# Four graph layers in one kernel: layer 0's quartered convolution given up, its norm folded into layer 1's projection, inputs laid out before the launch, query and key splits made by pairs of graphs

## The chip, the cores and the metric

The kernel runs on one core of a Trainium2 chip. The metric is the device time of one launch, in microseconds (us); lower is better. What Python does with the arrays before and after the launch is outside it. The engines are called PE (TensorE), DVE (VectorE), ACT (ScalarE), POOL (GpSimd) and SP (the queue that issues most DMAs).

## The reference, cut to what matters

64 graphs of 128 nodes with 128 features, all in float32. Four layers, each with a residual and a layer norm:

```
h  = relu(bn1(conv1(x^T)));  h = bn2(conv2(h))          # conv2: 17 taps over the nodes
x_conv = relu(h + x^T)^T
s = x @ w_se.T + b_se;  A = exp(-dist(s)) * adj
x_nmp = A @ relu(x @ w_msg.T + b_msg)
gi = [x_conv, x_nmp] @ w_ih.T + b_ih;  gh = x @ w_hh.T + b_hh
r, z = sigmoid(gi_r + gh_r), sigmoid(gi_z + gh_z);  n = tanh(gi_n + r*gh_n)
x = layernorm(x + (1-z)*n + z*x)                                    # layer 0

h = x @ W (4 heads);  e = leaky(e_i + e_j) masked by adj
x = layernorm(x + softmax(e) @ h)                                   # layer 1

q, k, v = x@Wq+bq, x@Wk+bk, x@Wv+bv (8 heads of 16)
p = softmax(masked(q k^T / 4));  x = layernorm(x + (p v)@Wo + bo)   # layer 2

h = x@W.T+b;  att = sigmoid(s1_i + s2_j + att_b) * adj * masks, rows normed
x = layernorm(x + att @ h * mask)                                   # layer 3
```

## The kernel before

A *quad* is four graphs, so that a tile of a quad is 128x512 numbers, one bank of PSUM. There are 16 quads. The work is a software pipeline written out by hand: `ORDERS` gives each engine a list of pieces, each with the number of quads by which it lags (`("l0_project", 1)` at step t works on quad t-1), and `run` walks the list step by step. Each engine executes its list strictly in order; semaphores hold a piece until its inputs are there. So in a step one quad is in layer 0, one in layer 1, and others in layers 2 and 3, and their pieces are interleaved on each engine.

Names used later. Layer 0: `l0_transposes` turns the loaded x and adj with PE transposes (L543) into banks A and B, from where ACT copies `x0T` (L918) and DVE `adjT` (L1196). `l0_project` (L598, L600) is the first matmul on a quad: the places where L598 starts mark the steps. `l0_sum` (L633) is one part of the 17-tap convolution, 9 matmuls of 256 columns. `l0_conv` (L658) is the rest: the nodes are split into even and odd ones, POOL makes differences `hd` (L509, L510) and from these the differences of differences `dd` (L516, L518), and PE runs 26 matmuls of 128 columns. DVE puts the parts together in `l0_xc` (two instructions L1230 and one L1233). The gates follow (L664 to L682), then DVE's `l0_u` (L1247) and `l0_y` (L1252 to L1258), which gives `yT`, the sum before the norm, features on partitions. `l0_close` turns it back with PE (bank C), DVE takes the statistics (L1164, L1169), POOL the root (L481, L483), and DVE's `l0_apply` (L1175) writes the normed `x1`.

Layer 1: `l1_transposes` turns `x1` again (PE, bank D), ACT copies `x1T` (L966), `l1_values` multiplies with `w1e` (L701), ACT copies `h1e` (L970, two instructions of 272 columns). Then come scores, softmax and output for each graph. The norm gives `x2`.

Layer 2: `l2_project` (L759, L760, L762) makes q, k and v. q and k are split into three bf16 pieces each (ACT L1042, POOL L497, ACT L1047, POOL L502), one instruction for all four graphs of a side. SP stores the pieces to DRAM, a DMA per side (L404), and fetches them back in another arrangement in two halves of two graphs (L388, 6 DMAs a half, `l2_fetch`). A half overwrites the stack of the quad before it, so it waits until that quad's `l2_weights` are through with it. `l2_maximum` (L782, L784, eight jobs of two banks F and G, each reduced by DVE L1290) and later `l2_weights` (L804, L806) both use the stacks.

Ahead of the first quad stands a preparation: 36 loads of weights and vectors, PE transposes of all weights, copies to SBUF, and a chain of small DVE instructions that ends at L1155 before PE may go on to quad 0.

## Time and profile before

| | |
|---|---|
| median of 3 runs | 1025.37 us (1023.94 to 1028.61) |
| profiled execution | 1020.12 us, span 1018.2 us |
| busy PE, DVE, ACT, POOL | 85%, 63%, 58%, 29% of the span |
| DMA | 59.16 MB, mean 58 GB/s |

The page divides the span into 40 slices of 25.5 us. PE's digits are 3 and 8 in the first two, 8 or 9 from the third to the 33rd, and 7 to 2 at the end. Busy shares are of the union of an engine's instructions. A PE row's duration is the time until its results are out, so rows in a sequence overlap: what an instruction costs the engine is the distance from its start to the next one's start. A float32 matmul shows as two instructions, a float32 transpose as one.

### The profile page before, as it was taken

The page shows a single profiled execution, that of the slowest core. Times are in us where ns is not written, and L with a number is a line of the kernel's source. Part 1 is how long each engine was busy: PE and PEld are TensorE (multiplying, and loading weights), DVE is VectorE, ACT ScalarE, POOL GpSimd, SP SyncE. Part 2 cuts the span into 40 slices and gives each one's busy share as a digit, 9 for nine tenths or more (in the row PEclk, how much of TensorE's full clock was granted, in tenths as well). Part 3 has the DMA queues.
Part 4 walks back from the last instruction along what each step waited for, and adds up shares of the span by engine and source line. Part 5 has one row for each costly group of instructions (what it writes and reads, how often), then busy time and mean ns, then how long its engine had stood idle before and what let it go on. Part 6 is the DMA issues. An engine that isn't in the chain of part 4 may idle for free.

```text
span 1018.2 us, 19426 instructions
## 1 busy us (share of the span) xinstructions
PE 866.4 (85%) x6774; PEld 616.4 (61%) x6774; DVE 640.8 (63%) x1936; ACT 594.9 (58%) x1625; POOL 291.6 (29%) x367
## 2 busy tenths in 40 slices
PE   3878889989898989898999999898989897766442
PEld 3645647576666767675757676666767675544232
DVE  3243455464958586777777685859595766755544
ACT  2245656666666766766767676766667665743221
POOL 5120413050515142332424140505151421331010
PEclk8999898999999999999999999999999998888685
DMA  4000021112121212122221221121212021212100
GB/s 123 21 22 1 24 87 50 60 61 64 59 69 58 81 57 74 65 64 67 62 68 61 67 66 55 48 79 58 81 57 84 34 69 49 60 57 84 45 11 21
DMA packets 63239, 59.16 MB, mean 58 GB/s; under 512 B 5250, under 2 KB 55639, under 8 KB 62967
## 3 DMA queue, kind: packets, MB, share of 16 engines
q1 hardware_dynamic: 62358, 57.26, 17.6%
q8 instruction: 54, 0.88, 0.4%
q0 software_dynamic: 304, 0.66, 0.3%
q14 instruction: 43, 0.34, 0.1%
q10 hardware_dynamic: 480, 0.01, 0.0%
HBM read 40.74 MB, written 17.17 MB: 57 GB/s over the span
## 4 chain that ended last, share of the span: by engine, by line
PE 60%; DVE 23%; issue 7%; ACT 3%; POOL 2%; DMA 2%; SPq 1%; DVEq 0%; POOLq 0%; ACTq 0%
PE bankC L658 6%; PE bankB L633 4%; PE bankA L658 4%; DVE x L1175 3%; DVE stats L1164 2%; PE bankH L818 2%; PE bankD L543 2%; PE bankI L871 2%; PE bankB L612 2%; PE bankF L759 2%; PE bankH L543 2%; POOL rstd L483 2%; PE bankA L681 2%; PE bankG L760 2%; PE bankF L804 2%
## 5 line engine op out<-in xcount | busy, mean ns | idle before, releaser
L481 POOL TENSOR_SCALAR ve<-mv 128x4 f32<-128x4 f32 x64 | 20.6, 321 | 497.4 <-DVE mv L1169 496.2
L994 ACT ACTIVATE p<-zl,nm 128x128 f32<-128x128 f32 x244 | 94.6, 396 | 24.5 <-DVE nm L1268 24.4
L984 ACT ACTIVATE zl<-bankD,h1e 128x128 f32<-128x128 f32 x244 | 69.4, 368 | 35.1 <-PE bankD L725 32.5
L658 PE MATMUL bankC<-dd,w2T 128*128 128x128 f32 x544 | 78.3, 279 | 0.0
L633 PE MATMUL bankB<-h,tap2T 128*128 128x256 f32 x256 | 77.0, 399 | 0.7 <-ACT ea L936 0.7
L658 PEld LDWEIGHTS bankC<-dd,w2T 128*128 128x128 f32 x544 | 69.1, 189 | 4.1 <-issue 3.0
L483 POOL TENSOR_TENSOR rstd<-ve,half 128x4 f32<-128x4 f32 x64 | 68.3, 1067 | 5.3
L502 POOL TENSOR_TENSOR pieces<-rest,pieces 128x512 bf16<-128x512 f32 x32 | 36.4, 1158 | 80.7 <-ACT pieces L1047 80.7
L1290 DVE TENSOR_REDUCE nm<-bankF 128x4 f32<-128x512 f32 x64 | 44.0, 687 | 20.8 <-PE bankF L784 19.3
L1268 DVE TENSOR_REDUCE nm<-zl 128x4 f32<-128x512 f32 x61 | 41.5, 680 | 20.3 <-ACT zl L984 20.2
L994 ACT ACTIVATION_READ_ACCUMULATOR p<-zl,nm 128x1 f32 x244 | 47.5, 195 | 0.0
L1290 DVE TENSOR_REDUCE nm<-bankG 128x4 f32<-128x512 f32 x64 | 43.8, 685 | 3.7 <-PE bankG L784 3.7
L497 POOL TENSOR_TENSOR rest<-qf,pieces 128x512 f32<-128x512 f32 x32 | 40.4, 1282 | 15.1 <-ACT pieces L1042 15.1
L1239 DVE TENSOR_SCALAR r1T<-rT 128x512 f32<-128x512 f32 x16 | 6.8, 427 | 58.1 <-ACT rT L951 58.1
L1069 ACT ACTIVATE o2T<-bankH 128x128 f32<-128x128 f32 x61 | 16.9, 278 | 43.7 <-PE bankH L543 42.2
L525 POOL TENSOR_TENSOR aT<-ea,adjT 128x512 f32<-128x512 f32 x16 | 20.3, 1269 | 77.1 <-ACT ea L936 77.1
L633 PEld LDWEIGHTS bankB<-h,tap2T 128*128 128x128 f32 x256 | 40.7, 190 | 2.3 <-ACT ea L936 0.9
L1164 DVE BATCH_NORM_STATS2 stats<-y 128x6 f32<-128x128 f32 x192 | 41.6, 279 | 0.6
L1299 DVE RECIPROCAL rc<-bankH 128x8 f32<-128x8 f32 x61 | 12.5, 205 | 46.0 <-PE bankH L543 45.9
L782 PE MATMUL bankF<-mask,ident 128*128 128x512 bf16 x64 | 24.9, 388 | 18.4 <-DVE nm L1290 9.7
L871 PE MATMUL bankI<-h3x,w2raw 128*128 128x129 f32 x128 | 25.4, 330 | 17.7 <-DVE y L1359 9.6
L1001 ACT ACTIVATE p1T<-bankD 128x512 f32<-128x512 f32 x61 | 35.8, 587 | 7.3 <-PE bankD L543 7.3
(353 smaller groups left out, 2478.0 us busy)
## 6 DMA issues: line engine op xcount, KB each, us to landing
turn_qk<-pieces SPq DMA_DIRECT2D x32, 384.0 KB, 3.1
kst<-turn_qk SPq DMA_DIRECT2D x64, 192.0 KB
qst<-turn_qk SPq DMA_DIRECT2D x64, 192.0 KB
x<-in_x SPq DMA_DIRECT2D x16, 256.0 KB, 3.0
adj<-in_adj SPq DMA_DIRECT2D x16, 256.0 KB, 3.4
out<-res SPq DMA_DIRECT2D x16, 256.0 KB, 3.6
kst<-turn_qk SPq DMA_DIRECT2D x32, 64.0 KB
qst<-turn_qk SPq DMA_DIRECT2D x32, 64.0 KB
```

Source lines behind the costliest of these rows:

```text
L483: g_.tensor_tensor(rstd[i][:, :], ve[i][:, :], half[:, :], ALU.pow).then_inc(rstd_r[i], 1)
L497: g_.tensor_tensor(rest[:, side, :, :], qf[:, side, :, :], pieces3[:, side, 0, :, :], ALU.subtract).then_inc(S["rest_r"], 1)
L502: g_.tensor_tensor(pieces3[:, side, 2, :, :], rest[:, side, :, :], pieces3[:, side, 1, :, :], ALU.subtract).then_inc(S["part2_r"], 1)
L543: return nc.tensor.transpose(o, i, ident[0:size, 0:size])
L633: last = mm(both, weights, h1[:, 1, :, j:j + HALF], start=j == 0, stop=j == PAIRS)
L658: last = mm(dst, weights, moving, start=b == 0, stop=b == last_b)
L871: last = mm(u3[:, g, :], att3[:, 2 * pair + g, :], h3x[:, 2 * pair + g, :], start=True, stop=True)
L984: last = a_(zls[lane(q, g)][:, h, :], bank1(q, g)[:, h, :], ACT.Prelu, bias=e1[:, g, h:h + 1], alpha=SLOPE)
L994: last = a_(p1s[lane(q, g)][:, h, :], zls[lane(q, g)][:, h, :], ACT.Exp, bias=nm1[:, g, h:h + 1], accum_out=den1[:, g, h:h + 1])
L1164: last = v.bn_stats(stats[i][:, g, :], src[:, g, :])
L1268: v.tensor_reduce(nm1[:, g, :], zls[lane(q, g)][:, :, :], AX.X, ALU.max, negate=True).then_inc(S["nm1_r"], 1)
L1290: v.tensor_reduce(nm2[:, H2 * (g // 2) + 4 * i:H2 * (g // 2) + 4 * i + 4, g % 2], (bF, bG)[i][:, :, :], AX.X, ALU.max, negate=True).then_i ...
```

## The change

It is a larger rework that touches these places:

- **Layout.** x and adj come into the kernel with features (or neighbours) on partitions, each load with 2 KB contiguous per partition. x goes straight into `x0T`, now two quads deep, adj straight into the `adjT` ring, now 7 quads. The PE transposes of `l0_transposes`, ACT's copy and DVE's copy of adj are gone; DVE's mask is made from `adjT`. Where the mask was the moving operand of PE it is now the stationary one, and the other way round.
- **Preparation.** All weights come ready-made in five tensors (`early`, `ident`, `taps`, `gates`, `late`). What is left to compute is hung into the first quad's pieces (`taps_once`, `first_layer_once`, `weights_once`, `third_layer_once`). PE waits only for `early`, `ident` and x before its first matmul.
- **Convolution.** `dd` is gone. `l0_conv` is 17 matmuls of 256 columns, `l0_xc` one DVE instruction.
- **Folded norm.** `w1e` is centred once by its column means. `l1_values` multiplies `yT` itself with it, and ACT's copy to `h1e` scales by `rstd` (four instructions of 136 columns). `l1_transposes` and the `x1T` copy are gone. `x1` is still made, for the residual.
- **Pairs.** Each piece of the split covers both sides (q and k) of two graphs, and a store holds one half, so that a fetch needs only its own half stored.
- **Orders.** `ORDERS` is another table on every engine. The lags between the layers are the same.

```diff
-    "PE": [ ("l2_weights", 5, 0, 0), ("l0_conv", 2, 17), ("l2_weights", 5, 0, 1), ("l1_turn", 3, 1), ...
+    "PE": [ ("l2_weights", 5, 2, 0), ("l0_conv", 2, 12), ("l2_weights", 5, 2, 1), ("l1_logits", 3, 3), ...
-    "SP": [ ("l0_transposes", 0), ("l2_fetch", 4, 1), ("l2_rows", 4), ("l2_parts", 3), ("l3_close", 7), ("l2_fetch", 3, 0) ],
+    "SP": [ ("l0_transposes", 1), ("l2_fetch", 5, 1), ("l2_rows", 5), ("l2_parts", 4), ("l3_close", 8), ("l2_fetch", 4, 0) ],
...
             def l0_transposes(q):          # SP
-                if later(q):
-                    sp.wait_ge(S["x0T_ps"], nth(q, 1, 0))
-                    sp.wait_ge(S["adj0T_ps"], nth(q, 1, 0))
-                    sp.wait_ge(S["mask_r"], nth(q, 1, 0))
-                sp.dma_start(x0[:, :, :], quad_of("x", q * QUAD)).then_inc(S["x0_in"], 16)
-                sp.dma_start(adj0[:, :, :], quad_of("adj", q * QUAD)).then_inc(S["adj0_in"], 16)
+                if q >= 2:
+                    sp.wait_ge(S["y0_r"], nth(q - 2, 1, 1))
+                sp.dma_start(x0(q), ins["x"][:, q * QUAD:q * QUAD + QUAD, :]).then_inc(...)
+                if q >= RING:
+                    sp.wait_ge(S["att3_r"], nth(q - RING, 1, 1))
+                sp.dma_start(adjT[:, place(q):place(q, QUAD), :], ins["adj"][...]).then_inc(...)
...
             def l2_parts(q):               # SP
-                for side in range(2):
-                    sp.wait_ge(S["part2_r"], nth(q, 2, side + 1))
-                    sp.dma_start(turn_qk[side]..., pieces3[:, side, :, :, :]...).then_inc(S["turn_w"], 16)
+                for r in range(2):
+                    if later(q):
+                        sp.wait_ge(S[f"stack{r}_in"], nth(q, 16 * STACK_LOADS, 0))
+                    sp.wait_ge(S["part2_r"], nth(q, 2, r + 1))
+                    sp.dma_start(turn_qk[:, :, r, :, :]..., pieces3[:, :, :, 2 * r:2 * r + 2, :]...).then_inc(S[f"turn{r}_w"], 16)
...
             def l0_messages(q):            # POOL
...
-                for f in range(2):
-                    g_.tensor_tensor(dd[:, f, :, :, 0:L]..., halves[:, :, f:f + L, 0], halves[:, :, 0:L, 1], ALU.subtract)
-                g_.tensor_tensor(dd[:, 0, 0, :, L:L + 1], ...)
...
-            def l0_transposes(q):          # PE
-                transposes(bA, x0).then_inc(S["x0T_ps"], 1)
-                transposes(bB, adj0).then_inc(S["adj0T_ps"], 1)
...
             def l0_conv(q, k):             # PE
-                if kind == "sum":
-                    weights = tap4T[:, b, s, :] if b < PAIRS // 2 else w2T[:, TAPS - 1, :]
-                    moving = hd[...][:, :, b:b + QUARTER, 1]
-                else:
-                    moving = dd[:, f, s, :, b:b + QUARTER]
-                last = mm(dst, weights, moving, start=b == 0, stop=b == last_b)
+                if k <= PAIRS:
+                    last = mm(even, w2T[:, 2 * k, :], hd[:, 0, :, k:k + HALF], start=k == 0, stop=k == PAIRS)
+                else:
+                    last = mm(odd, w2T[:, 2 * j + 1, :], hd[:, 1, :, j:j + HALF], start=j == 0, stop=j == PAIRS - 1)
...
-            def l1_transposes(q):          # PE
-                pe.wait_ge(S["x1_r"], nth(q, QUAD, QUAD))
-                transposes(bD, x1).then_inc(S["x1T_ps"], 1)
             def l1_values(q, r):
                 if r == 0:
-                    pe.wait_ge(S["x1T_r"], nth(q, 1, 1))
+                    pe.wait_ge(S["centre_d"], 1)
+                    pe.wait_ge(S["y0_r"], nth(q, 1, 1))
...
-                    last = mm(he1[:, g, :], x1T[:, 2 * r + g, :], w1e[:, :], start=True, stop=True)
+                    last = mm(he1[:, g, :], yT[:, 2 * r + g, :], w1e[:, :], start=True, stop=True)
...
             def l1_h(q, r):                # ACT
-                a_(h1e[:, 2 * r:2 * r + 2, :], he1[:, :, :], ACT.Copy).then_inc(S["h1x_r"], 1)
+                act.wait_ge(rstd_r[0], nth(q, 1, 1))
+                for g in range(2):
+                    last = a_(h1e[:, 2 * r + g, :], he1[:, g, :], ACT.Copy, scale=rstd[0][:, 2 * r + g:2 * r + g + 1])
+                last.then_inc(S["h1x_r"], 1)
```

Two places show how the instructions move. First PE, from the transposes of `yT` (the close of a quad's layer 0) on. Before:

```order
L543 MATMUL bankC<-ident,yT 128x128 x4
L598 MATMUL bankA<-x0T,w2T 128x512
L600 MATMUL bankB<-x0T,wseT 128x512
L543 MATMUL bankI<-ident,e 128x128 x4
L543 MATMUL bankH<-ident,u2s 128x128 x2
L605 MATMUL bankA<-w2T,x0T 128x128 x4
L543 MATMUL bankH<-ident,o 128x128
L543 MATMUL bankD<-ident,x 128x128 x4
L834 MATMUL bankH<-wo,o2T 128x128 x4
L701 MATMUL bankD<-w1e,x1T 128x136 x4
L543 MATMUL bankH<-ident,x 128x128 x4
L612 MATMUL bankB<-sbm,sa 128x128 x4
```

Here and below the same place in the changed kernel:

```order
L505 MATMUL bankC<-ident,yT 128x128 x4
L534 MATMUL bankA<-x0T,early 128x512
L537 MATMUL bankB<-x0T,early 128x512
L781 MATMUL bankI<-late,x3T 128x130 x2
L505 MATMUL bankH<-ident,u2s 128x128 x2
L505 MATMUL bankH<-ident,o 128x128
L542 MATMUL bankA<-early,x0T 128x128 x4
L762 MATMUL bankH<-late,o2T 128x128 x4
L627 MATMUL bankD<-late,yT 128x136 x2
L549 MATMUL bankB<-sbm,sa 128x128 x4
L505 MATMUL bankI<-ident,e 128x128 x4
L627 MATMUL bankD<-late,yT 128x136 x2
```

The transposes `bankD<-ident,x` of the normed `x1` are gone, the layer 1 projection reads `yT` and comes in two parts around the distances (`sbm,sa`), and the transposes of `x2` (`bankH<-ident,x`) have moved behind these rows, between convolution matmuls.

Second DVE, the instructions between the residual of layer 1 and the normed `x2`. Before:

```order
L1322 COPY e<-bankI 128x4
L1323 TENSOR_TENSOR hb<-bankI,bcast 128x256
L1272 RECIPROCAL rc<-den 128x16
L1275 TENSOR_TENSOR o<-bankD,rc 128x512
L1278 TENSOR_TENSOR y<-o,x 128x512
L1299 RECIPROCAL rc<-bankH 128x8
L1301 TENSOR_TENSOR o<-bankH,rc 128x128
L1175 TENSOR_SCALAR x<-bankC,mv,rstd 128x128 x4
L1164 BN_STATS stats<-y 128x6 x4
L1169 BN_AGGR mv<-stats 128x2 x4
L1330 SCALAR_TENSOR_TENSOR w2raw<-bankI,c,e 128x512
L1306 TENSOR_TENSOR y<-bankH,x2d 128x512
```

The same engine and place in the changed kernel, from the residual on:

```order
L1155 TENSOR_TENSOR y<-o,x 128x512
L1176 RECIPROCAL rc<-bankH 128x8
L1178 TENSOR_TENSOR o<-bankH,rc 128x128
L1056 TENSOR_SCALAR x<-bankC,mv,rstd 128x128 x4
L1045 BN_STATS stats<-y 128x6 x4
L1050 BN_AGGR mv<-stats 128x2 x4
L1081 TENSOR_SCALAR sbm<-sa 3x512
L1082 TENSOR_SCALAR sbm<-sa 3x512
L1199 COPY e<-bankI 128x4
L1200 TENSOR_TENSOR hb<-bankI,late 128x256
L1183 TENSOR_TENSOR y<-bankH,x2d 128x512
L1056 TENSOR_SCALAR x<-y,mv,rstd 128x128 x4
```

The two `sbm` instructions, for which layer 0's distances wait, now stand ahead of the normed `x2`, and layer 3's `l3_logits` (`<-bankI,c,e`) has moved behind it.

## Rows read from the trace of the kernel before

**Rows 1.** Page, part 1: engine, busy us (share of the span), instructions.
```profile
PE 866.4 (85%) x6774; PEld 616.4 (61%) x6774; DVE 640.8 (63%) x1936; ACT 594.9 (58%) x1625; POOL 291.6 (29%) x367
```
**Rows 2.** Timeline of PE: start us, us, instruction; first matmul of quads 0, 1, 4, 15.
```profile
25.84 2.08 PE L598 MATMUL bankA<-x0T,w2T 128*128 128x512 f32 x2
...
59.57 1.92 PE L598 MATMUL bankA<-x0T,w2T 128*128 128x512 f32 x2
...
201.59 1.02 PE L598 MATMUL bankA<-x0T,w2T 128*128 128x512 f32 x2
...
796.01 1.02 PE L598 MATMUL bankA<-x0T,w2T 128*128 128x512 f32 x2
```
**Rows 3.** Issues by line: KB each, median us to landing.
```profile
x<-in_x SPq DMA_DIRECT2D x16, 256.0 KB, 3.0
```
**Rows 4.** Chain of waits, start: start us, us, what.
```profile
4.36 5.15 DMA maskraw<-in_nodemask
```
**Rows 5.** Timeline of PE, a steady step: conv pieces, `l0_sum`, transposes, and their next rows.
```profile
435.87 1.09 PE L633 MATMUL bankB<-h,tap2T 128*128 128x256 f32 x4
436.79 0.38 PE L723 MATMUL bankD<-mask,ident 128*128 128x512 bf16 x1
...
444.83 1.06 PE L658 MATMUL bankC<-dd,w2T 128*128 128x128 f32 x8
445.73 0.38 PE L723 MATMUL bankD<-mask,ident 128*128 128x512 bf16 x1
...
467.29 0.63 PE L543 MATMUL bankA<-ident,x 128*128 128x128 f32 x4
467.75 0.60 PE L543 MATMUL bankB<-ident,adj 128*128 128x128 f32 x4
```
**Rows 6.** Timeline of PE, same step: places where it waits, [idle before <-releaser].
```profile
427.99 1.02 PE L759 MATMUL bankF<-x2T,wq 128*128 128x512 f32 x2
...
438.40 0.39 PE L782 MATMUL bankF<-mask,ident 128*128 128x512 bf16 x1 [0.51 <-DVE nm L1290]
...
465.32 1.02 PE L682 MATMUL bankA<-xcT,gateT 128*128 128x512 f32 x2
...
475.25 0.33 PE L543 MATMUL bankH<-ident,o 128*128 128x128 f32 x1 [0.24 <-DVE o L1301]
476.53 0.66 PE L543 MATMUL bankD<-ident,x 128*128 128x128 f32 x4 [0.95 <-DVE x L1175]
```
**Rows 7.** Timeline of DVE, same step.
```profile
466.45 0.69 DVE L1247 SCALAR_TENSOR_TENSOR uT<-tT,bankA 128x512 f32<-128x512 f32 x1 [2.77 <-PE bankA L682]
...
469.86 0.69 DVE L1258 SCALAR_TENSOR_TENSOR yT<-tT,r1T 128x512 f32<-128x512 f32 x1
470.47 0.68 DVE L1196 COPY adjT<-bankB 128x512 f32<-128x512 f32 x1
...
475.11 1.36 DVE L1175 TENSOR_SCALAR x<-bankC,mv,rstd 128x128 f32<-128x128 f32 x4
...
479.14 1.11 DVE L1175 TENSOR_SCALAR x<-y,mv,rstd 128x128 f32<-128x128 f32 x4 [0.24 <-POOL rstd L483]
```
**Rows 8.** Timeline of ACT, same step.
```profile
478.64 0.40 ACT L970 ACTIVATE h1e<-bankD 128x272 f32<-128x272 f32 x1 [0.82 <-PE bankD L701]
```
**Rows 9.** Timelines of POOL and DVE, same step.
```profile
433.87 2.73 POOL L497 TENSOR_TENSOR rest<-qf,pieces 128x512 f32<-128x512 f32 x2
...
434.37 1.21 DVE L1339 SCALAR_TENSOR_TENSOR th<-th,w2raw 128x512 f32<-128x512 f32 x1
```
**Rows 10.** Chain of waits, end: the last quad's fetch, and L1339 with POOL idle.
```profile
939.07 14.25 DMA qst<-turn_qk
...
1004.56 0.70 DVE th L1339
```
**Rows 11.** Timeline of SP's queue: second half of a fetch, steady step, first of 6 issues.
```profile
472.62 0.70 SPq L388 DMA_DIRECT2D kst<-turn_qk  x1
```
**Rows 12.** Waits of all engines: us in total, times, longest us.
```profile
PE bankF L782 <- DMA qst<-turn_qk: 8.5, 2, 7.5
```

More of the change, by code:

```diff
@@ L55 @@
 LAYERS = 4
-RING = 6
+RING = 7
 Q_PARTS = (0, 0, 0, 1, 1, 1, 2)
@@ L543, in transpose @@
                 return nc.tensor.transpose(o, i, ident[0:size, 0:size])
-            pe.wait_ge(S["pool_c"], EARLY_C)
-            pe.wait_ge(S["w_in"], 16 * 8)
-            for b in range(4):
-                for k in range(4):
-                    last = transpose(bank[b][:, k, :], w2raw[:, :, 4 * b + k])
-                last.then_inc(S["prep_ps"], 1)
-            transpose(bF[:, 0, :], w2raw[:, :, 16])
-            for k in range(3):
-                last = transpose(bF[:, k + 1, :], raw[:, k, :])
@@ L555, in _ @@
-            last.then_inc(S["prep_ps"], 1)
-            gates = [wihraw[:, c, b, :] for c in range(3) for b in range(2)] + [whhraw[:, c, :] for c in range(3)]
-            for b in range(2):
-                for k in range(4):
-                    last = transpose(bank[5 + b][:, k, :], gates[4 * b + k])
-                last.then_inc(S["prep_ps"], 1)
-            transpose(bI[:, 0, :], gates[8])
-            nc.tensor.transpose(bI[:, 1, 0:GRAPHS], maskraw[:, :], ident[0:GRAPHS, 0:GRAPHS])
-            pe.wait_ge(S["col_in"], 16 * 19)
@@ L604, in l0_messages @@
                 for g in graphs:
-                    last = mm(bA[:, g, :], x0T[:, g, :], w2T[:, 18, :], start=True, stop=True)
+                    last = mm(bA[:, g, :], x0(q)[:, g, :], early[:, column(EARLY, "msg")], start=True, stop=True)
                 last.then_inc(S["msg_ps"], 1)
@@ L1402, with get, wide, heads_last @@
     from concourse.bass_utils import run_bass_kernel_spmd
+    def get(name):
+        return np.asarray(inputs[name])
+    def wide(name):
+        return np.broadcast_to(get(name).reshape(1, -1), (128, get(name).size))
+    def heads_last(a):
+        return a.reshape(*a.shape[:-1], H2, D2).swapaxes(-1, -2).reshape(a.shape)
+    gnn, gates = "L0_gnn_", []
+    vectors = [get(gnn + n) for n in ("bn1_g", "bn1_b", "bn1_m", "bn1_v", "bn2_g", "bn2_b", "bn2_m", "bn2_v")]
+    vectors += list(get(gnn + "b_ih").reshape(3, 128)) + list(get(gnn + "b_hh").reshape(3, 128))
@@ new lines @@
+    vectors += [heads_last(get("L2_gnn_bq")), heads_last(get("L2_gnn_bk")), get("L2_gnn_bv"), get("L3_gnn_b"), get("L3_gnn_a1"), get("L3_gnn_a2")]
+    w_se, b_se = np.zeros((128, 128), np.float32), np.zeros((128, 1), np.float32)
+    for at in (0, 32):
+        w_se[:, at:at + 3] = get(gnn + "w_se").T
+        b_se[at:at + 3, 0] = get(gnn + "b_se")
+    early = dict(vectors=np.stack(vectors, 1), b_se=b_se, w_se=w_se, b_msg=wide(gnn + "b_msg"),
+                 conv1=get(gnn + "conv1_w")[:, :, 0].T, msg=get(gnn + "w_msg").T)
@@ new lines @@
+    late = dict(W1=np.pad(get("L1_gnn_W"), ((0, 0), (0, 2 * H1))), Wq=heads_last(get("L2_gnn_Wq")), Wk=heads_last(get("L2_gnn_Wk")),
+                Wv=get("L2_gnn_Wv"), Wo=get("L2_gnn_Wo"), a=wide("L1_gnn_a"), bo=wide("L2_gnn_bo"), b3=wide("L3_gnn_b"),
+                W3T=np.pad(get("L3_gnn_W").T, ((0, 0), (0, 2))), W3=get("L3_gnn_W"), att_b=wide("L3_gnn_att_b"), nodes=get("nodemask").T)
+    for c in range(3):
+        gates += [get(gnn + "w_ih")[128 * c:128 * c + 128, 128 * b:128 * b + 128].T for b in range(2)]
@@ L1404 @@
+    for c in range(3):
+        gates.append(get(gnn + "w_hh")[128 * c:128 * c + 128].T)
+    laid = dict(x=get("x").transpose(2, 0, 1), adj=get("adj").transpose(2, 0, 1), taps=get(gnn + "conv2_w").transpose(1, 2, 0),
+                gates=np.stack(gates, 1), ident=np.eye(128, dtype=np.float32), early=np.concatenate([early[n] for n in EARLY], 1), late=np.concatenate([late[n] for n in LATE], 1))
     nc = bacc.Bacc("TRN2", target_bir_lowering=False, num_devices=1)
     arrays, ins = {}, {}
-    for name in INS:
-        a = np.ascontiguousarray(inputs[name])
-        if a.ndim == 0:
-            a = a.reshape(1)
+    for name, a in laid.items():
+        a = np.ascontiguousarray(a)
```

430 lines of the change are left out of this document (174 added, 256 removed), and 77 rows, old and new, of the table ORDERS.

## The prediction, made before the changed kernel was run

> **What bounds the kernel now.** I read the page first: PE is busy 85% of the span, no other engine over 63% [rows 1]. So the question is where PE does not work. The slices say that it is low at the two ends, and the timeline of PE gives the steps [rows 2]. Quad 0 starts its first layer 0 matmul at 25.84, quad 1 at 59.57, quad 4 at 201.59, quad 15 at 796.01. The span thus has four parts: 25.8 us before any quad; 175.8 for four steps of filling; eleven steady steps of (796.01 - 201.59)/11 = 54.04; and 222.2 from quad 15's first matmul to the end.
>
> Inside a steady step I walked PE's timeline and took each instruction's distance to its successor. From the end of the last gate matmul (G = 465.32 + 0.86, the two instructions at 0.43) to the first query projection (427.99 + one period of 54.15 at this place = 482.14) are 15.96 us [rows 6]. The work in it, 23 groups at their distances (0.44 for four transposes [rows 5], 0.9 for four 128-column matmuls, 0.86 for 512 columns), sums to 11.2. So PE stands still for about 4.8 there, and 0.5 more waiting for a maximum [rows 6]: 5.3 of 54.04. The rows show only part as idle, since an engine that issues late still shows the previous result in flight. What it waits for is DVE, which from `uT` at 466.45 on runs nearly without a gap: `yT` done about 470.5, adj copied, statistics, layer 1's residual, `x1` from 475.11, `x2` from 479.14 [rows 7]. PE's own order waits behind `o`, `x`, `x`.
>
> **Start.** What goes is the wait for 2.2 MB of weights (the last needed lands at 4.36 + 5.15 = 9.51 [rows 4]), the transposes and DVE's chain. In the changed kernel the first matmul needs `early` (258 KB), the identity (64 KB) and x (256 KB), the first loads on their queues. A load of 256 KB lands 3.0 after its issue [rows 3]; issued at about 1 and 1.5 and sharing the engines I put the start at 4.8. Bounds: 3.8 (one load's landing) and 9.5 (the landing of rows 4, were the loads behind them to hold them up). Gain 25.84 - 4.8 = 21.0. The small DVE and POOL chain for scale and shift runs beside the first matmul of 2.08 [rows 2]. `taps` (1.1 MB) comes third after x and adj; at the rate of before (2.2 MB by 9.5) it is there when `l0_sum` wants it, some 8 after the start, but `tap2T` is made by DVE after the messages: 0.4 of waiting. The rest of the weights (1.3 MB) has 10 us more.
>
> **Convolution.** Four 128-column pieces take 445.73 - 444.83 = 0.90, two of 256 columns 436.79 - 435.87 = 0.92 with a change to bf16 and back [rows 5]; in a run of them 0.43 each (0.86 per 512 columns [rows 6]). The 26 pieces of a step, in ten runs, sum to 6.4. 17 pieces of 256 columns: 17 x 0.43 = 7.3 plus the same 0.5 for the changes = 7.8. PE gains 1.4 of work per step. That is the part that speaks against the change. If each came alone at 0.49 it would be 1.9, and in one run 0.9. On the other side `l0_xc` is one DVE instruction instead of three: 0.9 shorter on the way to the gates, and the table gives gate r only 1.9 of PE work behind the last piece, about what the shorter way takes (0.25 + 0.75 + 0.72 + hops). No gain and no loss. POOL's `dd` goes and had slack.
>
> **Transposes.** Twelve per step go from PE (x, adj, `x1`), 467.75 - 467.29 = 0.46 for four with a small delay, 0.44 without [rows 5]: 1.3 of work. ACT's two copies go too. By the Trainium skill (TensorE: Matmul & The Clock Gate, Terms) a float32 load and matmul have a transpose mode that is 4 times faster; against the 0.225 of a 128-column matmul that is 0.056 each and 0.7 for twelve, where the trace has 0.11 each, a factor of 2. By the page the forecast below would be 7 us higher. The trace's own distance is used.
>
> So PE's work per step is unchanged: 48.7 (54.04 - 5.3) + 1.4 - 1.3 = 48.8.
>
> **Stalls after.** I laid the new orders of PE and DVE on the durations of before, from G. `yT` is done at G + 4.4 as before (`u`, tanh, four DVE instructions). PE has 3.3 of work till then: 1.1 stalled. Transposes and two projections to 6.6, layer 3's second half and `u2s` to 7.3. Now `o` of graph 3: DVE reaches it after mask, statistics and layer 1's residual; before, `x1` followed it at y + 4.6 [rows 7], now without the adj copy (0.6) at y + 4.0, so 8.4, and PE stalls 1.3. Messages, `l2_close` and the first `l1_values` to 11.0. The distances need `sbm`: `x1` 1.3, statistics 1.2, `sbm` 0.85 after 8.4 give 11.8, so 0.9 stalled. ACT's copy with the scale needs POOL's root, done at about 7.7, earlier than its matmul: no wait. Distances, layer 3's transposes, second `l1_values`, a convolution sum to 14.1. `x2` is done at 13.9: no stall, where before PE waited for it. Two more sums cover ACT's copy `x2T`, and the projection starts at 15.5. Stalls 3.4 (rounded; 12.0 of work). After it eight maxima are spaced by sums and logits so that each reduction of 0.65 is over before its bank is wanted, and `l3_weights` stands behind all of them: 0 instead of 0.5. Together 3.4 against 5.3.
>
> ACT's `h1e`: four instructions for two, at most 0.40 each as the wider ones [rows 8], hence at most 0.8 more on an engine that loses two copies of 0.6: nothing.
>
> DVE's L1339 takes 1.21 while POOL's `rest` of 2.73 runs and 0.70 with POOL idle [rows 9, 10]: the two slow each other. In the new table it stands some 6 after that place, so it probably gets its 0.5 back, with slack on PE's side. The GPSIMD Engine Reference of the Trainium skill (the table of the engine's properties) names SBUF interfaces that GpSimd shares with VectorE, with contention for instructions with two SBUF inputs; the trace agrees.
>
> **Period.** 48.8 + 3.4 = 52.2, that is 1.8 less. Bounds: 48.8 (no stall) and 54.1 (stalls move to another wait). I take my own laying out. Eleven steps: -20.
>
> **Filling.** Step 0: +1.4 for the convolution, -0.9 for `l0_xc`, +0.4 for taps: +0.9. Steps 1 to 3 have few quads and longer waits on the way from layer 0 to layer 1, from which the `x1` transposes, the `x1T` copy and, for layer 1's matmuls, the norm itself drop out: -2, -3 and -2. Together -6.
>
> **End.** The step of quad 15 -2, its layer 1 and 2 entry -2, the pairs -2: for the last quad nothing covers the way through the split, and half a split and half a store come before the first fetch. But the 14.25 at 939.07 [rows 10] starts only when the stack is free and is queue time of twelve loads: it stays. Together -6. In steady steps the pairs give nothing: PE waited for a fetch twice in the whole run [rows 12].
>
> **Sum** against the profiled execution: 1020.1 - 21 - 6 - 20 - 6 = 967. The median of the runs was 5.3 above the profiled one; I carry that over: 972.
>
> **Rivals.**
> *The stalls stay.* DVE's chain from `uT` to the maxima loses only 0.6 + 0.9, and something that I took as covered (ACT between exponentials and copies, `o2T`) is late instead. Period 54.0. For it: PE's 5.3 are spread over many small waits. Against: `x2` and the maxima are really relieved. Time 972 + 20 + 5 (two fill steps and the end's step) = 997.
> *The table packs better than I see.* Stalls of 1.4 instead of 3.4, if layer 1's early projection lets DVE run ahead: 972 - 11 x 2 = 950.
> *Slower: the second half's fetch.* SP issues x and adj ahead of it [rows 11] and x now waits for `y0_r`. The half starts at 472.6, takes about 14 [rows 10], so lands near 487; PE wants it near 488.6 (434.50 plus a period). The maxima come earlier now, and adj waits for `att3_r` of seven quads before. Each microsecond past that margin is one per step; it turns the forecast of -53 into a loss from 4.5 per step late, and at 6 gives 972 + 12 x 6 = 1044. Against it: `yT` is done before the mask was, so the issue comes 1 to 2 earlier, the ring holds an att3 from long ago, DMA is a fifth busy.
> *Not what it says.* The pairs might not shorten anything, since the stack's release holds the fetch: +2, inside the forecast.
>
> **How the numbers follow.** Forecast 0.53, its own range 960 to 984. Stalls stay 0.24 (988 to 1004). Better packed 0.18 (940 to 960). Slower 0.04; about 0.01 for no change. The range 948 to 998 leaves out a part of each side. Half a percent, 5 us, is about what a measurement here can tell from no change. The 21 of the start lie in every case but the slower one and are larger than that; hence faster 0.95, same 0.02, slower 0.03.
>
> **What would show it.** First matmul of quad 0 at 4 to 6; over 9 says that the loads hold each other up. Distance of these matmuls in steady steps 51.5 to 53; at 54 the second case is true. PE's idle time before `bankH<-ident,x` gone, still there before `o` and the distances. Convolution pieces 0.43 apart. No row of PE waiting for `qst<-turn_qk` in steady steps. The stretch from quad 15's first matmul to the end near 216. Wrong would be a period over 54, or a start over 10.

## The result, and the profile after

The changed kernel takes 981.96 us (four runs, 981.36 to 982.35), the kernel before 1024.65 (1022.84 to 1028.61): a ratio of 0.958, 95% interval 0.955 to 0.961. The profiled execution took 981.89, its span is 980.2. Faster, as forecast, and inside the range, but 10 us above the forecast of 972.

Of the page of the kernel after, first the busy row that answers [rows 1], then the granted TensorE clock in 40 slices of 24.5 us, then the load of x (KB each, us to landing), which answers [rows 3]:

```profile
PE 852.7 (87%) x6264; PEld 589.2 (60%) x6264; DVE 600.1 (61%) x1873; ACT 576.0 (59%) x1617; POOL 253.7 (26%) x308
...
PEclk9999989999999999999999999999999998868575
...
x0T<-in_x SPq DMA_DIRECT2D x16, 256.0 KB, 2.8
```

PE does 510 instructions fewer in 14 us less. The clock is whole in the middle and falls in the last seven slices, from 808 us on; the end of quad 15's first step and the drain (the steps that no new quad enters) lie there.

PE's timeline of the kernel after, the first layer 0 matmul of quads 0, 1, 4 and 15 (these answer [rows 2]):

```profile
4.85 2.05 PE L534 MATMUL bankA<-x0T,early 128*128 128x512 f32 x2 [4.85 <-DMA x0T<-in_x]
...
44.09 1.90 PE L534 MATMUL bankA<-x0T,early 128*128 128x512 f32 x2
```

Quad 4 starts at 183.95 and quad 15 at 759.48. (In the other new kernels below the first matmul lies at 4.41 to 5.24.) The stretches are, of one profiled execution each:

| stretch | before | after | difference | forecast |
|---|---|---|---|---|
| up to quad 0's first matmul | 25.84 | 4.85 | -21.0 | -21.0 |
| step 0 | 33.73 | 39.24 | +5.5 | +0.9 |
| steps 1 to 3 | 142.02 | 139.86 | -2.2 | -7 |
| eleven steady steps | 54.04 each | 52.32 each | -18.9 | -20 |
| from quad 15's first matmul to the end | 222.2 | 220.7 | -1.5 | -6 |

The sum is -38, where -53 was forecast. The execution profiled before (1020.1) lay below the runs around it and the one profiled after did not, so the 5.3 that the forecast carried over were not there in the new kernel; without them it would have been 967, and the four terms at fault (4.6, 4.8, 1.1 and 4.5) make up the 15 between.

One profiled execution is not exact to a microsecond at the two ends: in six kernels of the next section that keep the end and its order (all but for something small in each step, in the first step or in the pairs), the stretch from quad 15's first matmul on takes 215.4 to 219.5 and steps 1 to 3 take 138.3 to 140.1. So the 220.7 above is a long one. Steady steps that nothing changes repeat to 0.02.

### The profile page after: what moved, and what is told of

Same layout as the page of the kernel before. It is cut to its first block, busy times and chain, and to the rows that moved or that the text cites. A ratio compares the mean times of both kernels' runs of the same rounds, so it can differ in the third digit from the quotient of the medians.

```text
span 980.2 us, 18323 instructions
## 1 busy us (share of the span) xinstructions
PE 852.7 (87%) x6264; PEld 589.2 (60%) x6264; DVE 600.1 (61%) x1873; ACT 576.0 (59%) x1617; POOL 253.7 (26%) x308
## 4 chain that ended last, share of the span: by engine, by line
PE 71%; DVE 17%; issue 5%; ACT 4%; DMA 2%; SPq 1%; POOL 0%; DVEq 0%; POOLq 0%; ACTq 0%
PE bankC L580 7%; PE bankB L569 7%; PE bankC L583 6%; PE bankH L746 3%; DVE stats L1045 3%; PE bankH L505 3%; PE bankI L801 2%; PE bankD L505 2%; PE bankB L549 2%; DVE x L1056 2%; PE bankF L732 2%; PE bankA L594 2%; PE bankG L732 2%; PE bankI L505 2%; PE bankF L734 2%
## 5 line engine op out<-in xcount | busy, mean ns | idle before, releaser
L450 POOL TENSOR_SCALAR ve<-mv 128x4 f32<-128x4 f32 x64 | 15.7, 245 | 530.2 <-DVE mv L1050 530.2
L580 PE MATMUL bankC<-hd,w2T 128*128 128x256 f32 x288 | 82.4, 393 | 0.0
L569 PE MATMUL bankB<-h,tap2T 128*128 128x256 f32 x256 | 77.0, 408 | 2.0 <-ACT ea L839 2.0
L583 PE MATMUL bankC<-hd,w2T 128*128 128x256 f32 x256 | 69.0, 386 | 0.0
L580 PEld LDWEIGHTS bankC<-hd,w2T 128*128 128x128 f32 x288 | 47.5, 189 | 7.6 <-issue 3.0
L569 PEld LDWEIGHTS bankB<-h,tap2T 128*128 128x128 f32 x256 | 44.7, 198 | 7.4 <-issue 1.9
L583 PEld LDWEIGHTS bankC<-hd,w2T 128*128 128x128 f32 x256 | 44.2, 189 | 4.6 <-issue 0.4
L466 POOL TENSOR_TENSOR rest<-qf,pieces 128x512 f32<-128x512 f32 x32 | 36.4, 1156 | 29.4 <-ACT pieces L946 29.4
L801 PE MATMUL bankI<-h3x,loan 128*128 128x129 f32 x128 | 25.0, 326 | 20.3 <-DVE loan L1218 12.2
L505 PE MATMUL bankH<-ident,o 128*128 128x128 f32 x61 | 18.7, 307 | 25.0 <-DVE o L1178 25.0
L969 ACT ACTIVATE u2s<-bankH 128x256 f32<-128x256 f32 x61 | 23.4, 383 | 28.7 <-PE bankH L746 28.7
```

The costliest lines, as they stand in the source:

```text
L505: return nc.tensor.transpose(o, i, ident[0:size, 0:size])
L569: last = mm(both, weights, h1[:, 1, :, j:j + HALF], start=j == 0, stop=j == PAIRS)
L580: last = mm(even, w2T[:, 2 * k, :], hd[:, 0, :, k:k + HALF], start=k == 0, stop=k == PAIRS)
L583: last = mm(odd, w2T[:, 2 * j + 1, :], hd[:, 1, :, j:j + HALF], start=j == 0, stop=j == PAIRS - 1)
L801: last = mm(u3[:, g, :], att3[:, 2 * pair + g, :], h3x[:, 2 * pair + g, :], start=True, stop=True)
```

## What was tested

Two theories stood. One: the forecast's steps are right in the steady part, and what is missing lies in step 0 and at the end, in things that hide behind each other (table load, fills, clock). The rival: TensorE's clock alone is the missing part, in step 0 as at the end. All differences of the middle are given as the period, the distance of two quads' first layer 0 matmuls. Where nothing else is said it is the mean of the eleven steady steps: 52.32 in the kernel after, where most single steps take 52.34.

### The transposes put back

```diff
+                transposes(bA, x0(q))      # ahead of L534, and so for bB and bD
```

> The changed kernel with twelve transposes per quad put back on TensorE at the places where they stood before (four into bank A ahead of the first projection, four into bank B ahead of the second, four into bank D ahead of layer 1's projection); their results are overwritten, nothing waits for them and the copies of before are not put back. Theory: a steady step is TensorE's work plus its waits. Twelve transposes are 12 x 0.11 = 1.3 of work. The eight ahead of the projections (0.9) stand behind the wait for yT and ahead of the waits for o and sbm, so they fill standing time: the waits were 1.3 and 0.9 after the change. Then the step grows by 0 to 0.4 and the kernel by 0 to 7, to 982 to 989. Rival (TensorE-bound, every bit of work counts): 1.3 x 15 = 20, to 1002. By the skill's factor of 4 (0.056 each) the rival would give 10.

Measured: 982.21 (981.09 to 985.35), period 52.67. Twelve transposes of 0.11 are 1.3 us of work a step and cost 0.35. The timeline of PE in this kernel shows where the rest went:

```profile
503.93 0.33 PE L505 MATMUL bankH<-ident,o 128*128 128x128 f32 x1 [0.63 <-DVE o L1181]
...
507.23 1.13 PE L551 MATMUL bankB<-sbm,sa 67*128 67x128 f32 x8 [0.29 <-DVE sbm L1085]
```

In the kernel after the same two waits are 1.12 and 0.72 (below): 0.9 of the 1.3 only filled them. The theory holds; taking work off PE there is worth 0.35 a step, not 1.3. The period's 3.9 do not show in the total: the end took 215.7 in the execution profiled here, for 220.7.

### The convolution in 26 pieces of 128 columns

The sums are not the convolution here: each of 26 products goes to its own quarter, so the output is another.

```diff
-                    last = mm(even, w2T[:, 2 * k, :], hd[:, 0, :, k:k + HALF], ...)
+                for p in range(26 * k // TAPS, 26 * (k + 1) // TAPS):
+                    last = mm(dst, w2T[:, p % TAPS, :], hd[:, m // 2, :, p - first:p - first + HALF // 2], ...)
```

> The changed kernel with the 17 convolution matmuls of 256 columns replaced by 26 of 128 columns, as many as before the change, in the same 17 places of the order; what they multiply is not the convolution, so the output is not the reference's, and the differences of differences that they would need are not made. Theory: the wider pieces cost 1.4 per step and stand in the stretch where TensorE has no waits, so the step shrinks by 1.2 to 1.4, 16 steps: 959 to 963. Rival: less work there lets the ScalarE chain (exponentials, copies) show through as new waits, and less than half comes out: 972 to 982.

Measured: 962.71 (960.01 to 965.69), ratio 0.940 (0.935 to 0.945), period 51.12: -1.20. Both waits stay at 1.12 and 0.72. The theory holds: the wider convolution is a loss of 1.2 a step that the change pays, and this work, between waits, counts nearly in full.

### The folded norm undone

```diff
-                    last = mm(he1[:, g, :], yT[:, 2 * r + g, :], w1e[:, :], ...)
+                    transposes(bD, x1).then_inc(S["x1T_ps"], 1)
+                    last = mm(he1[:, g, :], x1T[:, 2 * r + g, :], w1e[:, :], ...)
```

> The changed kernel with the folded norm undone: layer 1's projection waits for the normed x1, TensorE turns it (4 transposes), ScalarE copies it, and h1e is copied unscaled in two instructions; the order tables stay. Theory: x1 is ready 0.8 before TensorE comes to the projection, so the wait for it costs nothing, but the transposes (0.44) and the way through the copy (0.2 + 0.6 + 0.1) put 1.3 into the in-order TensorE queue, partly ahead of the wait for sbm (0.9), which swallows as much: the step grows by 0.4 to 0.7, the kernel by 6 to 12, to 988 to 994. Rival (the folding is what shortened the step by most of its 1.7): 1.3 to 1.7 per step, 1002 to 1008.

Measured: 982.7 (981.61 to 984.29), period 52.75, step 1 at 41.81 for 41.02. So the fold is worth 0.43 a step (as expected) and 0.8 in step 1. The total missed (988 to 994 was expected): the eleven steps are 4.7 longer, but this execution's end took 217.1 us for 220.7 and its steps 1 to 3 together 138.6 for 139.9, both within the spread named above. PE waits 0.69 for ACT's `x1T` in place of 0.72 for `sbm`:

```profile
452.89 0.73 PE L630 MATMUL bankD<-late,x1T 128*128 128x136 f32 x4 [0.69 <-ACT x1T L873]
```

### The old orders with the new code

The tables are those of the kernel before, with the pieces that no longer exist taken out: the transposes and the convolution's pieces 17 to 25, so that half of layer 2's weights stand without one between them.

Against the kernel before:

```diff
-        ("l2_weights", 5, 2, 0), ("l0_conv", 2, 18), ("l0_conv", 2, 19), ("l0_conv", 2, 20), ("l2_weights", 5, 2, 1),
+        ("l2_weights", 5, 2, 0), ("l2_weights", 5, 2, 1),
```

> The code of the changed kernel with the order tables of the kernel before (minus the pieces that no longer exist: the two transposes and nine of the 26 convolution pieces). It tells how much of the gain is the code and how much the order. Theory (the gain of 1.9 in waits per step came from the new order on VectorE: sbm and the residual's place, layer 3's weights behind the maxima): with the old order the step has the work of 48.8, the waits lose the adj copy only, 0.6 to 1: 53.2 to 53.8, and the kernel is at 997 to 1006. Rival (code alone, any order does): 980 to 986.

Measured: 1058.07 (1057.75 to 1060.7), ratio 1.033 (1.029 to 1.037), slower than before. Both expectations fell. The steps alternate, 59.1 to 59.4 and 57.02. PE's timeline, the step that starts at 424.11:

```profile
428.88 1.16 PE L764 MATMUL bankH<-late,o2T 128*128 128x128 f32 x8 [0.37 <-ACT o2T L975]
...
431.23 0.73 PE L629 MATMUL bankD<-late,yT 128*128 128x136 f32 x4 [0.73 <-ACT h1e L873]
433.23 0.86 PE L507 MATMUL bankH<-ident,x 128*128 128x128 f32 x4 [1.27 <-DVE x L1058]
434.10 2.04 PE L551 MATMUL bankB<-sbm,sa 67*128 67x128 f32 x8
435.93 1.91 PE L689 MATMUL bankF<-x2T,late 128*128 128x512 f32 x2
437.64 1.92 PE L690 MATMUL bankG<-x2T,late 128*128 128x512 f32 x2
```

After the third wait the projections start 1.71 apart; at the full rate they are 0.86 apart. The granted clock of this step is 0.94, of the next 1.00, with the same three waits in it.

### The same with five matmuls ahead of the wait for x

```diff
+                    for i in range(5):
+                        nc.tensor.matmul(bH[:, i % QUAD, :], mean[:, :], mean[:, :], ...)
                 pe.wait_ge(S["x2_r"], nth(q, QUAD, QUAD))
```

> The changed kernel under the old order of pieces, which took 1058 us with a period of 58.0, with five matmuls of a constant (0.22 us each) ahead of TensorE's wait for x of layer 2 in each quad. Theory (some 3 us of each of its steps are lost because the clock falls at that wait of 1.27 us and the matmuls behind it run at 1.2 GHz): they run at 2.4 GHz again, period 54.5 to 55.5, 1015 to 1030. Rival (the clock falls for what TensorE does over a longer stretch, or the step is set by another engine): period over 57, above 1050.

Measured: 1043.51 (1042.17 to 1047.79), ratio to before 1.020 (1.017 to 1.023), the steady steps 57.02 but for the first of them (55.31), clock 1.00. The theory's mechanism is shown, its period of 54.5 to 55.5 is not: the fall of the clock costs 2.2 in every second step, 14.6 in all. The rival's period (over 57) was met, its total (above 1050) was not. The other 4.7 of each step (57.02 against 52.32) lie in the order of the pieces, the places left empty among them; the runs do not part these two. So the new code needs its new tables, and the forecast had no term for that: it laid out the new order only.

### Matmuls ahead of the first projection

```diff
+            pe.wait_ge(S["pool_c"], 2)
+            for i in range(8):
+                nc.tensor.matmul(bC[:, i % QUAD, :], mean[:, :], mean[:, :], ...)
             pe.wait_ge(S["w_in"], 16)
```

> The changed kernel with eight matmuls of fp32, 128x128, on a constant, on TensorE before its first wait for a transfer; nothing reads them. Theory (TensorE's granted clock is what the first quad lost: the projection and the first distances ran at half clock until about 18 us, when TensorE came out of long waits): the matmuls raise the clock ahead of the projection, so L537 and L542 take 0.9 and 1.1 in place of 1.9 and 2.07, and the second quad's projection starts 2 to 4 us earlier: 978 to 980. Rival (step 0 is as long as its chain of loads, ScalarE and VectorE, and the clock only fills the gaps): within 1 us of 982.

Measured: 980.45 (979.75 to 980.66). The projections run at the full rate (1.06 and 1.02), yet step 0 is 38.74, only 0.5 shorter, where 2 to 4 were expected. The total lies 1.5 below 982, between the two expectations. PE waits 3.12 for `sbm` here, whose first copy took 2.09 on DVE, and behind this wait it is back at half the rate. PE's timeline of this kernel:

```profile
12.69 2.05 PE L552 MATMUL bankB<-sbm,sa 67*128 67x128 f32 x8 [3.12 <-DVE sbm L1085]
...
15.52 4.67 PE L572 MATMUL bankB<-h,tap2T 128*128 128x256 f32 x14 [0.78 <-ACT ea L842]
```

So the faster projections only lengthen the wait behind them, as the rival says. It is no test of the clock in the whole step, since the clock did not stay up.

### The table early, `kst` filled late

```diff
+            a_(sc[:, 14:15], half[:, 0:1], ACT.Relu)     # ACT, ahead of its first wait for PE
-            const(g_.memset(kst[:, :, :, :, :], 1.0))    # POOL's preparation
+                if q == 0:                               # behind aT in l0_distances
+                    const(g_.memset(kst[:, :, :, :, :], 1.0))
```

> The changed kernel with two things out of the first quad's way: ScalarE loads its function table ahead of its first wait for TensorE (1.28 us at 7.00 in the changed kernel), and GpSimd fills kst (3.51 us at 8.27) after its part of the first distances in place of before. Theory (both lie on the first quad's path): -1.3 for the table and -0.8 for the copy of sbm, which took 1.34 beside that fill and 0.54 in the kernel before: 979.5 to 980.5. Rival (another wait, for the load of adj or the clock, ends later): within 0.7 us of 982.

Measured: 976.4 (974.02 to 977.73), ratio to before 0.955 (0.951 to 0.959), with the kernel of the last experiment below the fastest here that computes everything. Step 0 takes 34.94 in place of 39.24: -4.3, twice what was expected. The chain of waits of the kernel after, from the first projection (start us, us, what):

```profile
4.85 2.06 PE bankA L534 x2
...
7.00 1.28 ACT L825
8.30 1.24 ACT h L825
...
10.00 0.69 ACT sa L833
...
10.71 1.34 DVE sbm L1081
...
12.08 0.91 DVE sbm L1082
...
13.12 2.06 PE bankB L549 x8
...
15.95 5.37 PE bankB L569 x14
```

and of the kernel with table and fill moved:

```profile
4.41 2.05 PE bankA L536 x2
...
8.21 0.68 ACT sa L836
8.91 0.69 ACT sa L837
9.62 0.41 DVE sbm L1085
10.07 0.42 DVE sbm L1086
...
12.86 3.31 PE bankB L571 x14
```

The table load (1.28) is gone from the chain. `sbm` takes 0.41 + 0.42 for 1.34 + 0.91: in the kernel after the first copy stood beside the fill of `kst` (GpSimd, 8.27 to 11.78), the second beside `hd` (11.86 to 12.69), and here GpSimd is idle at both. What stood between the first projection and the sums is 8.45 for 11.10. The rest is PE: its fourteen sums take 3.31 for 5.37, at 2.4 GHz from their start. The last row that runs at half the rate here is the messages' matmul at 7.96; the distances at 10.63 already take 1.13 for 2.05. In the experiment above the clock had been raised earlier and was lost again in the wait of 3.12 for `sbm`. Table and fill were moved together, so their shares, and that of the clock which came with them, are read from rows and not parted by runs.

### One more operation on VectorE

```diff
+                v.tensor_tensor(spare[:, :, :], adjT[...], adjT[...], ALU.add)    # ahead of the mask, L1077
```

> The changed kernel with one more operation of 128x512 fp32 on VectorE in every quad, ahead of the mask, whose output nobody reads. Theory (in a steady step VectorE ends the waits of 1.1 and 0.7 us for o and sbm, so its time is on the path): some 0.7 us a step over sixteen steps, 8 to 12 in all: 990 to 994. Rival (VectorE has room at that place, the work is absorbed, as an engine that waits 30% of the time could): within 2 us of 982.

Measured: 986.06 (984.46 to 991.2). Single steps take 52.83 for 52.34, +0.49 each; the mean of the eleven is 52.75, +0.43. DVE, then PE, of the kernel with it:

```profile
446.61 0.68 DVE L1078 TENSOR_TENSOR spare<-adjT 128x512 f32<-128x512 f32 x1
447.21 0.42 DVE L1079 TENSOR_SCALAR mask<-adjT 128x512 bf16<-128x512 f32 x1
```

```profile
451.00 0.33 PE L506 MATMUL bankH<-ident,o 128*128 128x128 f32 x1 [1.61 <-DVE o L1180]
```

The next instruction starts 0.60 later, and the wait for `o` grows from 1.12 to 1.61: 0.49, all of it in the step. The mechanism is shown, DVE sets the step at this place; the size was missed, since the total gained only 4 (the eleven steps give 4.7, and the end of this execution is 1.8 shorter).

### VectorE's order moved

```diff
-         ("l2_output", 4, 3), ("l0_apply", 1), ("l1_norm", 2), ("l0_project", 0), ...
+         ("l2_output", 4, 3), ("l1_sum", 2), ("l0_apply", 1), ("l0_project", 0), ("l1_norm", 2), ...
```

> The changed kernel with two pieces of VectorE's order moved: sbm of the next quad ahead of the normalization of layer 1, and the residual sum of layer 1 as a piece of its own behind the last `o` of layer 2. Nothing is left out. Theory (TensorE's waits of 1.1 us for `o` and 0.7 for sbm set the step): both shrink to 0.2 or less, what waits behind them gets about as much later as it must, period 51.0 to 51.6 in place of 52.3, in all 963 to 971. Rival (the added 0.69 on VectorE cost 0.5 a step, so VectorE's order hands on the wait to x of layer 2, which then comes as much later): period 52.0 to 52.5, 976 to 983.

Measured: 996.03 (993.73 to 999.39), period 53.41 in some steps, 54.2 to 54.6 in others. Slower by 14, a miss for both. DVE's timeline there:

```profile
455.22 1.23 DVE L1157 TENSOR_TENSOR y<-o,x 128x512 f32<-128x512 f32 x1
```

and PE's:

```profile
455.36 0.33 PE L505 MATMUL bankH<-ident,o 128*128 128x128 f32 x1 [0.62 <-DVE o L1180]
...
458.78 1.13 PE L549 MATMUL bankB<-sbm,sa 67*128 67x128 f32 x8 [0.83 <-DVE sbm L1082]
460.38 0.65 PE L505 MATMUL bankI<-ident,e 128*128 128x128 f32 x4 [0.47 <-DVE hb L1202]
462.59 0.66 PE L505 MATMUL bankH<-ident,x 128*128 128x128 f32 x4 [0.66 <-DVE x L1056]
```

The wait for `o` halves, but the residual sum now runs beside POOL's two sums `hd` and takes 1.23 for 0.69, and two waits appear that were not there. In the longer steps the granted clock is 0.97 and PE's sums (L569, four instructions) ahead of the query projection take 1.55 for 1.04. The order in the changed kernel is better than the one I would have drawn.

### All three together

Its differences are those of the three above.

> The kernel with VectorE's order moved, with the table loaded early, kst filled late and the eight matmuls ahead of the first projection. Theory (the parts add up, since one acts on the steady steps, the others on the first quad, where the table and kst gave 4.3 us in step 0 and the matmuls 0.5 to 1.5): 5 to 6 below the kernel with VectorE's order alone. Rival (the second quad's projection meets a later limit, as adj or the gates): within 2 of it.

Measured: 994.65 (991.66 to 995.84). Only 1.4 below the order alone: the theory's 5 to 6 missed, the rival's size (within 2) came true. Step 0 is 3.5 shorter (36.30 for 39.79), and quad 3 starts 1.4 earlier (131.24 for 132.67): under this order the filling steps take the gain back. What limits them I did not settle.

### The pairs undone

```diff
-                for r in range(2):
-                    a_(pair3(pieces3[:, :, 0, :, :], r), pair3(qf, r), ACT.Copy)...
+                for side, ready in ((0, "qf_r"), (1, "kf_r")):
+                    a_(pieces3[:, side, 0, :, :], qf[:, side, :, :], ACT.Copy)...
```

> The changed kernel with the pairs undone: query and key pieces are split and stored by side, as in the kernel before, so that the first half's fetch needs both stores. Theory (pairs do nothing in a steady step, where the fetch is a whole step ahead of its use, and bring the last quad's first fetch forward): 982 to 984, the steady step 52.3 as now, the last quad's maxima 1 to 2 us later. Rival (the earlier fetch is what shortened the last quad's way to its maxima by 4.5 us): 985 to 987.

Measured: 980.41 (five runs, 974.73 to 982.68), period 52.32. No difference in total that can be told, and below both expectations; the pairs do nothing in a steady step. The last quad's second half of maxima starts 147.9 after quad 15's first matmul, where the kernel after has 152.9 and 1 to 2 later was expected; but this was the fastest of five executions, 5.7 below their median, and the other kernels with the pairs and the new order on TensorE have 148.3 to 154.0. So the runs show no gain of the pairs at the end either. At the end PE waits for the last quad's second half with them and without (rows of all waits: us in total, times, longest); after:

```profile
PE bankF L710 <- DMA qst<-turn_qk: 6.8, 1, 6.8
```

and with the pairs undone:

```profile
PE bankF L711 <- DMA qst<-turn_qk: 7.0, 2, 6.8
```

### Matmuls in the waits of the end

```diff
+                warm(q, QUADS - 1, {2: 6, 4: 26}.get(job, 0))     # l2_maximum; such lines in eight pieces, 2 to 26 each
```

> The changed kernel with matmuls of a constant with itself (0.22 us each, read by nobody) in front of TensorE's waits from the last quad's layer 2 on, about as many as fill each wait seen there; no wait and no order changes. Theory (the clock of 0.74 and 0.59 there is a cost of its own, since matmuls of 1.02 take 2.0 and pairs of 0.22 take 0.42 on the chain): the clock holds near 1.00 and the end gets 6 to 12 us shorter: 970 to 976. Rival (the end is a chain of transfers, VectorE and ScalarE, beside which TensorE's rate hardly counts; the matmuls overrun some waits): within 3 us of 982, above or below.

Measured: 977.09 (974.45 to 977.86), ratio to before 0.953 (0.951 to 0.956): 4.9 less. The row of the stretch from 912 to the end (us; busy us and instructions of PE, PEld, DVE, ACT, POOL; granted clock, DMA share, GB/s) of the kernel after:

```profile
912.00:980.00 68.00, 30.66 (x201) 20.52 (x201) 31.88 (x125) 12.94 (x27) 7.42 (x12) 0.63 0.05 17
```

and with the matmuls:

```profile
912.00:972.00 60.00, 41.37 (x342) 34.47 (x340) 29.55 (x122) 12.94 (x27) 7.42 (x12) 0.88 0.05 19
```

From the last quad's second half of maxima to the end are 67.8 us after and 63.6 here. In nine of the other ten kernels with the new order on TensorE this stretch takes 67.3 to 67.9 (66.8 in the tenth), so 4 us of it are the clock's. The other 60 no run here changed; the waits in them are for DVE, ACT and transfers. Both expectations are half right: a mechanism of the first, a size between the two.

## Why the prediction was right, and where not

The total lies in the range of 960 to 984, but not because every term was right, and by luck in part: the 5.3 carried over from the spread of the kernel before were not there, and without them the forecast is 967, 15 too low. All four terms that were off were off the same way. The start and the steady steps, which were right, give 39.9 us; step 0 takes back 5.5 of it, and the rest gives 3.7.

**Start**: right, 4.85 for 4.8. The first matmul waits for x last; the loads behind it did not hold it up to the 9.5 of the upper bound.

**Convolution**: right. 1.4 was forecast, 1.2 measured by undoing it. PE's pieces stand 0.43 to 0.44 apart in a run, as assumed.

**Transposes**: the count was right, 0.11 each (0.44 for four, e.g. `C<-ident,yT` at 445.00 and its successor at 445.44). Their worth of 1.3 as a term of its own was not: 0.9 of it only became waits. It did no harm, since the waits had been laid out with the transposes already gone. By the Trainium skill (TensorE: Matmul & The Clock Gate, Terms) float32 transposes have a mode four times faster, an estimate of 0.056 each from that factor; the trace of the kernel after has 0.11 again, a factor of two.

**Stalls**: right in place and nearly in size. PE's timeline of the kernel after:

```profile
445.00 0.60 PE L505 MATMUL bankC<-ident,yT 128*128 128x128 f32 x4
445.44 1.02 PE L534 MATMUL bankA<-x0T,early 128*128 128x512 f32 x2
...
449.10 0.33 PE L505 MATMUL bankH<-ident,o 128*128 128x128 f32 x1 [1.12 <-DVE o L1178]
...
452.41 1.13 PE L549 MATMUL bankB<-sbm,sa 67*128 67x128 f32 x8 [0.72 <-DVE sbm L1082]
...
454.82 0.60 PE L505 MATMUL bankH<-ident,x 128*128 128x128 f32 x4
...
456.13 1.10 PE L687 MATMUL bankF<-x2T,late 128*128 128x512 f32 x2
```

1.12 for the forecast 1.3 and 0.72 for 0.9. None stands before the transposes of `x2` (`bankH<-ident,x`), where the kernel before had this:

```profile
480.31 0.66 PE L543 MATMUL bankH<-ident,x 128*128 128x128 f32 x4 [0.48 <-DVE x L1175]
```

The wait of 0.95 of [rows 6] was for the normed `x1`, whose transposes are gone. The third wait of the forecast, 1.1 ahead of the transposes of `yT`, shows as no row of its own: they start at G + 4.9 for 4.4, and the rows ahead of them show two waits of 0.19 (G = 440.12, the end of the last gate matmul). The query projection starts at G + 16.0 for 15.5. The period is 52.32 for 52.2. The experiments bear it out: transposes added fill those two waits, work added to DVE lengthens the first. No wait for `h1e` stands there, so ACT's four narrower instructions cost nothing, and in a steady step the eight maxima wait for nothing. The case of stalls that stay (a period of 54.0) and that of better packing (stalls of 1.4) are both excluded by the period; 1.12 + 0.72 alone are more than the 1.4.

**VectorE beside GpSimd**: right. L1216, that was L1339 in [rows 9], takes 0.69 for 1.21:

```profile
467.71 0.69 DVE L1216 SCALAR_TENSOR_TENSOR th<-th,loan 128x512 f32<-128x512 f32 x1
```

**Pairs and the second half's fetch**: nothing in steady steps, right. PE waits for `qst` only at the last quad. The -2 given to the end for the pairs was not there.

**Step 0** is the first term that failed: +0.9 forecast, +5.5 measured. I costed instructions at durations taken from before, where the same ones stood behind 25 us of preparation. Now the head is short, and what used to lie beside the loads stands beside quad 0. The fill of `kst` (3.51 us on POOL) stands next to `sbm`. ACT's table load (1.28) stands ahead of its first function; before, two of its loads lay in the preparation (8.37 and 16.15) and a third at 30.64, beside `sbm` on DVE. And PE runs at half the rate longer: its fourteen sums take 5.37, in the kernel before 3.31 (33.95). The granted clock of the profile reads 1.00 for this stretch and does not show it; the rows do, the two projections starting 1.84 apart for 0.86. Moving the first two away gave back 4.3, the clock in the sums with them. The 0.4 for `tap2T` was hidden in the kernel after and shows as a wait of 1.10 once the rest is gone.

**Steps 1 to 3** failed by 5: -7 forecast, -2.2 measured. The -2, -3 and -2 for the fold are the sizes that failed: with the fold undone step 1 is 0.8 longer, not 2, and the three steps together are not longer at all (138.6 for 139.9). What else holds these steps was not settled.

**End**: -6 forecast, -1.5 measured. The step that failed is that the new order costs nothing in the drain: it had no term. The second half of the last quad's maxima does start 4.5 us nearer to quad 15's first matmul, as thought (152.9 for 157.4), and then 67.8 us follow for 64.8. Of the kernel before:

```profile
977.39 0.65 PE L543 MATMUL bankI<-ident,e 128*128 128x128 f32 x4
...
984.28 1.19 PE L871 MATMUL bankI<-h3x,w2raw 128*128 128x129 f32 x4 [3.41 <-DVE w2raw L1341]
```

and of the kernel after:

```profile
919.07 1.23 PE L801 MATMUL bankI<-h3x,loan 128*128 128x129 f32 x4 [1.00 <-DVE loan L1218]
...
922.89 0.63 PE L732 MATMUL bankF<-mask,ident 128*128 128x512 bf16 x1
...
940.04 1.16 PE L762 MATMUL bankH<-late,o2T 128*128 128x128 f32 x8 [0.37 <-ACT o2T L973]
941.03 0.60 PE L505 MATMUL bankI<-ident,e 128*128 128x128 f32 x4
946.51 1.23 PE L801 MATMUL bankI<-h3x,loan 128*128 128x129 f32 x4 [4.88 <-DVE loan L1218]
```

In the new order layer 3's rows (`ident,e`) of quad 14 stand behind `l2_close` (L762), before ahead of it (L834, at 979.72), and the chain to its output starts behind the last quad's layer 2; PE waits 4.88 for 3.41. The weights too start 10.5 us behind the second half of the maxima for 9.6, with a wait of 1.00 for `loan` in layer 3's first output matmul, where the kernel before had none. In a steady step other work covers this, in the drain nothing does.

Two runs above put the old orders back under the new code and so test it. From the last quad's second half of maxima to the end they take 64.1 (the old orders) and 64.0 (with the five matmuls), for 67.8. The same place in the kernel with the old orders:

```profile
1015.30 0.65 PE L507 MATMUL bankI<-ident,e 128*128 128x128 f32 x4
...
1022.19 1.23 PE L803 MATMUL bankI<-h3x,loan 128*128 128x129 f32 x4 [3.40 <-DVE loan L1220]
```

So 3.7 us of the drain are the new orders' and not the new code's. Nor is the clock the difference: over the last 68 us it was 0.65 before and is 0.63 after. These runs changed the orders of all engines at once; that it is the place of layer 3's rows, and not another, is read from the rows.

## What to carry to other kernels

When a change shortens the head, redo the first step with what now stands beside it: a fill on one engine, a table load, a clock not yet up. Durations taken from behind a long preparation are too short there. An order that is good in the steady state is to be read once more for the drain, where its covers are gone. And work taken from the bounding engine counts in full only where that engine is not about to wait: twelve transposes of 1.3 us gave 0.35, the convolution's 1.4 gave 1.2. Read the profile's rows, and not its granted clock alone: in the first step it showed 1.00 over matmuls that ran at half the rate.

## What the runs showed that I had not expected

Short waits can cost twice. Under the old order three waits of 0.37, 0.73 and 1.27 us were followed by matmuls at 1.2 GHz in one step and at 2.4 in the next, and 1.1 us of idle matmuls in the last of these waits kept all steps at 2.4 and saved 14.6 us of 1058. In the drain the same trick holds the clock at 0.88 instead of 0.63 and saves 4.9.

A fill on GpSimd holds up a tiny copy on VectorE: `sbm`'s 3 partitions of 512 took 0.41 alone, 1.34 and 2.09 beside it. In both cases the copy ended 0.27 to 0.28 us behind the end of the fill (12.05 behind 11.78, 11.62 behind 11.34), however early it had started. So its length was set by where the fill stood, as if the copy had waited for its end. That it has three partitions only does not make it short: alone it takes 0.42, as an operation of 128x512 (`mask<-adjT`) does.
